# Products with block-diagonal inverses as 32x32 diagonal tiles on compact blocks

### What does this kernel compute?

```python
def step(state, ts):
    q_t, k_t, v_t, g_t, b_t = ts
    state = state * g_t[..., None, None]
    kv_mem = jnp.einsum('bhk,bhkv->bhv', k_t, state)
    delta = b_t[..., None] * (v_t - kv_mem)
    state = state + jnp.einsum('bhk,bhv->bhkv', k_t, delta)
    o_t = jnp.einsum('bhk,bhkv->bhv', q_t, state)
    return (state, o_t)
_, core = lax.scan(step, state0, (qs, ks_, vs, ge, bs_))
...
core = core * (1.0 + norm_w)
core = core * jax.nn.silu(z)
return jnp.einsum('bsv,hv->bsh', core, W_out)
```

### Which lines change?

`xinv` and `a21` hold only the 32x32 blocks, each on its 32 partitions, with no zeros beside them. Each product of a 128x128 block-diagonal matrix becomes four products of 32x32 blocks, each on the tile of the array at row b*32 and column b*32. VectorE makes `a21` in one operation instead of four, the memsets of the zeros are gone, and the inverses still go through DRAM, in the same transfers with a contiguous 2 KB per partition at the destination. The waits of `solve` are merged: where a projection runs ahead of a group of products, the waits of that group (both value heads at once) stand before the last matmul of the projection, and the second part of the z projection is now issued from `solve`.

```diff
@@ -98,7 +98,7 @@
         a_diag = sb("a_diag", [P, 2, REP, QUADS, HALF])
         sub_x = sb("sub_x", [P, HALF // 2, HALF])
         sub_t = sb("sub_t", [P, HALF // 2, HALF])
-        xinv = sb("xinv", [P, PARTS, P])
+        xinv = sb("xinv", [P, PARTS, HALF])
         vt = sb("vt", [P, REP, 2, QUADS, DH])
         u2 = vt[:, :, 0]
         attn = sb("attn", [P, TILES, D])
@@ -110,7 +110,7 @@
         arena = sb("arena", [P, 4 * 2 * TOK], stack=steps)
         core = sb("core", [P, REP, TOK], stack=steps)
         osq = sb("osq", [P, REP, TOK], stack=steps)
-        a21 = [sb(f"a21{s}", [P, REP, QUADS, P], stack=steps) for s in range(2)]
+        a21 = [sb(f"a21{s}", [P, REP, QUADS, HALF], stack=steps) for s in range(2)]
         u1 = sb("u1", [P, REP, QUADS, DH], stack=steps)
         sub_a = sb("sub_a", [P, HALF, HALF], stack=steps)
 
@@ -327,10 +327,11 @@
                 sp.dma_start(scr_x.rearrange("b a g c t -> (b a g) (c t)"),
                              sub_x[:].rearrange("p c t -> p (c t)")).then_inc(s_xout, 16)
                 sp.wait_ge(s_xout, at["x_out"])
-                sp.wait_ge(s_xfree, at["x_out"])
+                if n.at_least(1):
+                    sp.wait_ge(s_xfree, at["step"])
                 for b in range(QB):
                     for par in range(2):
-                        sp.dma_start(xinv[b * HALF + par:(b + 1) * HALF:2, :, b * HALF:(b + 1) * HALF],
+                        sp.dma_start(xinv[b * HALF + par:(b + 1) * HALF:2],
                                      scr_x[b, par].rearrange("g c t -> c g t")).then_inc(s_xin, 16)
                 if last >= 1:
                     sp.dma_start(sub_x[:].rearrange("p c t -> p (c t)"), io["eye"]).then_inc(s_eye, 16)
@@ -355,9 +356,6 @@
 
         @block.gpsimd
         def _(pool):
-            nc.gpsimd.memset(xinv[:], 0.0).then_inc(s_xfree, 16)
-            for tile in (a21[0], a21[1]):
-                nc.gpsimd.memset(tile[:], 0.0).then_inc(s_zero, 1)
             nc.gpsimd.memset(sqsum[:], 0.0).then_inc(s_zero, 1)
 
             def split(n):
@@ -400,7 +398,7 @@
             for t in range(8):
                 nc.gpsimd.tensor_tensor(gtri[1][t], gate[:, t, HH:].unsqueeze(2).broadcast_to([P, HH, HALF]),
                                         upto.unsqueeze(1).broadcast_to([P, HH, HALF]), ALU.mult).then_inc(s_gtri, 1)
-            pool.wait_ge(s_zero, 3)
+            pool.wait_ge(s_zero, 1)
             schedule(pool, period)
             pool.wait_ge(s_sub, SUBS * NK)
             sum_squares(Step(NK - 2))
@@ -823,12 +821,8 @@
                 dec = decay[:, n.lin(1)]
                 if n.at_least(2):
                     dve.wait_ge(s_ay, n.lin(2, -2))
-                for b in range(QB):
-                    rows, cols = slice(b * HALF, (b + 1) * HALF), slice(b * HALF, (b + 1) * HALF)
-                    nc.vector.tensor_tensor(
-                        a21[n.slot][rows, :, :, cols],
-                        kq1v[rows, :, 1, HALF:].unsqueeze(1).broadcast_to([HALF, REP, QUADS, HALF]),
-                        dec[rows, :, :, HALF:2 * HALF], ALU.mult).then_inc(s_a21, 1)
+                nc.vector.tensor_tensor(a21[n.slot][:], kq1v[:, :, 1, HALF:].unsqueeze(1).broadcast_to([P, REP, QUADS, HALF]),
+                                        dec[:, :, :, HALF:2 * HALF], ALU.mult).then_inc(s_a21, 1)
 
             def p_blocks(n):
 
@@ -880,7 +874,6 @@
                 convolve(n, 1)
                 if not n.at_least(1):
                     finish_decays(n)
-                    dve.wait_ge(s_zero, 3)
                 convolve(n, 2)
                 if two is not None:
                     add_out(two, (0, 1))
@@ -1023,14 +1016,16 @@
                         ins = mm(out, later, tri[part // 2], start=True, stop=True)
                     ins.then_inc(s_diff, 1)
 
-            def exact(out, split, col, x_cols):
+            def exact(out, split, col, x_cols, ready=None):
 
                 terms = [(kc, a, b) for kc in range(KC) for a, b in ((0, x_hi), (0, x_lo), (1, x_hi))]
                 for k, (kc, a, x) in enumerate(terms):
+                    if ready is not None and k == len(terms) - 1:
+                        ready()
                     ins = mm(out, split[:, a, col(kc)], x[:, kc, x_cols], start=(k == 0), stop=(k == len(terms) - 1))
                 return ins
 
-            def project(n, units):
+            def project(n, units, ready=None):
 
                 if units[0] == 0:
                     pe.wait_ge(s_wlo, n.lin(1, 1))
@@ -1052,7 +1047,7 @@
                         else:
                             pe.wait_ge(s_ln, n.lin(1))
                     exact(conv_bank[u][:], w_split, lambda kc: slice((kc * CONV_BLKS + blk) * P, (kc * CONV_BLKS + blk + 1) * P),
-                          slice(h * BANK, (h + 1) * BANK)).then_inc(s_proj, 1)
+                          slice(h * BANK, (h + 1) * BANK), ready).then_inc(s_proj, 1)
 
             def sums(n):
 
@@ -1064,7 +1059,7 @@
                              tile_position=(0, b * HALF))
                 ins.then_inc(s_ss, 1)
 
-            def project_z(n, units, final=False):
+            def project_z(n, units, final=False, ready=None):
                 if units[0] == 0:
                     pe.wait_ge(s_zlo, n.lin(1, 1))
                 for u in units:
@@ -1080,7 +1075,7 @@
                     else:
                         pe.wait_ge(s_conv, n.lin(UNITS, UNITS + u + 5))
                     exact(z_bank[u][:], wz_split, lambda kc: slice((kc * REP + u // TH) * P, (kc * REP + u // TH + 1) * P),
-                          slice((u % TH) * BANK, (u % TH + 1) * BANK)).then_inc(s_z, 1)
+                          slice((u % TH) * BANK, (u % TH + 1) * BANK), ready if u == units[-1] else None).then_inc(s_z, 1)
 
             def keys_queries(n):
 
@@ -1110,32 +1105,54 @@
                                                   v[:, r, (2 * q + half) * P:(2 * q + half + 1) * P], ident)
                     ins.then_inc(s_vt, 1)
 
+            def diagonal(out, blocks, rows_of):
+
+                for q in range(QUADS):
+                    for b in range(QB):
+                        rows = slice(b * HALF, (b + 1) * HALF)
+                        ins = mm(out[rows, q * DH:(q + 1) * DH], blocks(rows, q), rows_of(rows, q),
+                                 start=True, stop=True, tile_position=(b * HALF, b * HALF))
+                return ins
+
             def solve(n, ahead=None):
 
-                pe.wait_ge(s_xin, n.lin(128, 128))
+                def inverses_ready():
+
+                    pe.wait_ge(s_xin, n.lin(128, 128))
+                    if n.at_least(1):
+                        pe.wait_ge(s_opa, n.lin(4, 4))
+                    pe.wait_ge(s_vtc, n.lin(4, 4))
+
+                def first_ready():
+
+                    pe.wait_ge(s_a21, n.lin(1, 1))
+                    pe.wait_ge(s_u1c, n.lin(2, 2))
+
+                def sides_ready():
+
+                    pe.wait_ge(s_r2, n.lin(2, 2))
+
+                if ahead is not None:
+                    project_z(n, (2, 3), ready=inverses_ready)
+                else:
+                    inverses_ready()
                 for r in range(REP):
-                    if n.at_least(1):
-                        pe.wait_ge(s_opa, n.lin(4, 4 + r - 1))
-                    pe.wait_ge(s_vtc, n.lin(4, 3 + r))
-                    for q in range(QUADS):
-                        ins = mm(sv[r][:, q * DH:(q + 1) * DH], xinv[:, r * QUADS + q], vt[:, r, 0, q], start=True, stop=True)
-                    ins.then_inc(s_u1, 1)
+                    diagonal(sv[r], lambda rows, q: xinv[rows, r * QUADS + q],
+                             lambda rows, q: vt[rows, r, 0, q]).then_inc(s_u1, 1)
                 if ahead is not None:
-                    project(ahead, (0,))
-                pe.wait_ge(s_a21, n.lin(4, 4))
+                    project(ahead, (0,), ready=first_ready)
+                else:
+                    first_ready()
                 for r in range(REP):
-                    pe.wait_ge(s_u1c, n.lin(2, r + 1))
-                    for q in range(QUADS):
-                        ins = mm(sv[r][:, q * DH:(q + 1) * DH], a21[n.slot][:, r, q], u1[:, r, q], start=True, stop=True)
-                    ins.then_inc(s_ay, 1)
+                    diagonal(sv[r], lambda rows, q: a21[n.slot][rows, r, q],
+                             lambda rows, q: u1[rows, r, q]).then_inc(s_ay, 1)
                 if ahead is not None:
-                    project(ahead, (1,))
+                    project(ahead, (1,), ready=sides_ready)
+                else:
+                    sides_ready()
                 for r in range(REP):
-                    pe.wait_ge(s_r2, n.lin(2, r + 1))
-                    for q in range(QUADS):
-                        ins = mm(sv[r][:, q * DH:(q + 1) * DH], xinv[:, REP * QUADS + r * QUADS + q], vt[:, r, 1, q],
-                                 start=True, stop=True)
-                    ins.then_inc(s_u2, 1)
```

(8 more changed lines are left out.)

### Where does the old version spend its time?

How to read it: one execution, slowest core, us unless ns; L and a number is a source line. 1 busy time by engine, 2 the same in 40 slices (tenths; PEclk the granted TensorE clock), 3 DMA queues, 4 the chain that set the end, 5 groups by cost and what they waited for, 6 DMA issues and landing times. The chain is left out here.

```text
span 824.4 us, 16998 instructions
## 1 busy us (share of the span) xinstructions
PE 725.2 (88%) x5330; PEld 586.2 (71%) x5330; DVE 654.0 (79%) x1236; ACT 507.0 (62%) x907; POOL 527.5 (64%) x1030
## 2 busy tenths in 40 slices
PE   5975899898989898989898989898989998772788
PEld 4544478777777777877787777777787877661368
DVE  4959859888888888888888888888888887348783
ACT  3676758484848485848585748575757575122661
POOL 3506768677777777777777786778686853693200
PEclk9999899999999999999999999999999999995979
DMA  3100020211112111202020202020302036100001
GB/s 104 56 0 27 18 74 23 70 28 65 41 49 56 34 42 47 65 25 68 22 56 33 57 33 79 11 65 25 85 5 65 2 86 235 33 0 0 2 0 52
DMA packets 54258, 37.80 MB, mean 46 GB/s; under 512 B 39120, under 2 KB 43472, under 8 KB 53840
## 3 DMA queue, kind: packets, MB, share of 16 engines
q1 hardware_dynamic: 54224, 37.38, 15.7%
HBM read 32.12 MB, written 5.24 MB: 45 GB/s over the span
## 5 line engine op out<-in xcount | busy, mean ns | idle before, releaser
L782 DVE SCALAR_TENSOR_TENSOR arena<-bank,w_tap,arena 128x504 f32<-128x504 f32 (+2 forms) x384 | 255.0, 727 | 28.1 <-ACT arena L497 25.3
L378 POOL TENSOR_TENSOR sub_t<-sub_a,sub_x 128x126 f32<-128x126 f32 (+22 forms) x476 | 176.1, 370 | 119.2 <-DVE sub_a L818 71.5
L380 POOL TENSOR_TENSOR sub_x<-sub_x,sub_t 128x126 f32<-128x126 f32 (+22 forms) x476 | 185.0, 389 | 37.3
L1030 PE MATMUL bank<-x_hi,w_split 128*128 128x512 f32 x512 | 189.9, 419 | 6.1 <-POOL w_split L366 3.8
L1030 PEld LDWEIGHTS bank<-x_hi,w_split 128*128 128x128 f32 x512 | 98.1, 192 | 41.1 <-DVE arena L782 14.3
L1179 PE MATMUL bank<-w_out,core 128*128 128x256 f32 x512 | 122.4, 388 | 3.1 <-DVE core L868 2.2
L497 ACT ACTIVATE arena<-bank,w_tap 128x512 f32<-128x512 f32 x128 | 85.9, 686 | 43.3 <-PE bank L1030 43.3
L1179 PEld LDWEIGHTS bank<-w_out,core 128*128 128x128 f32 x512 | 97.2, 193 | 19.2 <-DVE core L868 2.4
L1030 PE MATMUL bank<-x_lo,w_split 128*128 128x512 f32 x256 | 101.4, 396 | 0.0
L1030 PE MATMUL bank<-x_hi,wz_split 128*128 128x512 f32 x256 | 93.5, 417 | 7.5 <-DVE arena L782 6.8
L396 POOL TENSOR_TENSOR sqsum<-sqsum,osq 128x1024 f32<-128x1024 f32 x32 | 77.3, 2417 | 20.7 <-DVE sub_x L756 17.7
(11 more groups left out here) (153 smaller groups left out, 1424.1 us busy)
## 6 DMA issues: line engine op xcount, KB each, us to landing
w_raw<-in_w_qkv SPq DMA_DIRECT2D x16, 512.0 KB, 4.5
w_out<-in_w_out SPq DMA_DIRECT2D x16, 257.0 KB, 3.9
wz_raw<-in_w_z SPq DMA_DIRECT2D x16, 256.0 KB, 3.2
sub_x<-in_eye SPq DMA_DIRECT2D x16, 256.0 KB, 3.0
scr_x<-sub_x SPq DMA_DIRECT2D x16, 256.0 KB, 2.0
xinv<-scr_x SPq DMA_DIRECT2D x128, 32.0 KB, 2.2
arena<-in_w SPq DMA_DIRECT2D x2, 1024.0 KB, 5.0
attn<-in_x SPq DMA_DIRECT2D x2, 512.0 KB, 3.9
```

Source lines behind the costliest of these rows:

```text
L378: nc.gpsimd.tensor_tensor(sub_t[:, 0:c, 0:r], a_col, x_row, ALU.mult).then_inc(s_sub, 1)
L380: nc.gpsimd.tensor_tensor(sub_x[:, 0:c, s + 1:], sub_x[:, 0:c, s + 1:], sub_t[:, 0:c, 0:r], ALU.subtract).then_inc(s_sub, 1)
L782: ins = nc.vector.scalar_tensor_tensor(out, pre, w_tap[n.slot][:, blk * TAPS + tap:blk * TAPS + tap + 1], out, ALU.mult, ALU.add)
L1030: ins = mm(out, split[:, a, col(kc)], x[:, kc, x_cols], start=(k == 0), stop=(k == len(terms) - 1))
```

### How fast was the old version?

| | |
|---|---|
| time before, median of 3 runs | 828.31 us (828.22 to 829.82) |
| time of the profiled execution | 826.15 us, its span 824.4 us |
| TensorE busy | 725.2 us (88%), 5330 matmul instructions |
| VectorE busy | 654.0 us (79%) |
| ScalarE busy | 507.0 us (62%) |
| GpSimd busy | 527.5 us (64%) |
| mean granted TensorE clock | 0.959 of full speed |

### What was predicted before the run?

TensorE was taken to set the pace; 0.4 us from the earlier first product, 0.3 from the tiled groups and 0.2 from the waits made 0.9 us for each of about 15 steps, 14 us, so 814 us, range 801 to 825.

### What happened to the run time?

Slower: a run takes 1.4% more time than it did.

| | before | changed |
|---|---|---|
| time, median of 4 runs | 828.26 us (826.10 to 829.82) | 840.24 us (837.30 to 841.42) |
| time of the profiled execution | 826.15 us | 837.30 us |
| its span | 824.4 us | 835.5 us |
| TensorE matmul instructions | 5330 | 7634 |
| VectorE busy | 654.0 us | 628.8 us |

The ratio is 1.0141, with a 95% interval of 1.0106 to 1.0176: slower by 1.4%, where 1.7% faster had been forecast.

The account below looks back on a forecast made before the run.

Parts of the forecast that it names:

- VectorE's part: Ahead of the first product with the inverses: a21 in one operation of about 0.4 us, product about 0.4 us earlier per step.
- The size of the tiled groups: Three groups of products: 64 diagonal tiles at 26 to 28 ns, 1.7 us per group, gaining 0.3 us per step.
- the strongest way to slower: Groups of products: tiles overlap only in pairs, 3.5 us per group, 5 us more per step, near 890 us; slower 0.11.
- The waits: Projections: waits ahead of the last matmul instead of after it close small gaps, another 0.2 us per step.
- a forecast gain of 0.9 us per step: Sum over the earlier first product, the tiled groups and the waits, for about 15 steps: 14 us.

### Why was the prediction wrong?

**The main cause was not in the forecast: TensorE's loop body outgrew its instruction store, the memory that the engine takes its instructions from.** The sum had no term for it. Four small matmuls for one large one raised the body of the loop (two periods) from 1,270 to 1,845 instructions by the trace. Nine blocks of 16 KB were now fetched in every turn, where the kernel before had fetched one in a stretch of 428 us with five turns. After the jump back TensorE stood still for 2.3 to 2.8 us, and behind four of the five stalls it ran at half clock (1.2 instead of 2.4 GHz, granted share 0.61 over the 3.8 us behind one of them) for a while. The five turns cost 17.3 us; the 5.9 us that half clock had cost the kernel before went away; the difference is 11.4 us, against 12.0 us between the medians (840.24 and 828.26). The proof is the changed kernel with TensorE's loop written out, the same instructions and waits without the jump: 826.9 us instead of 840.2, and no stall at those places. The loop of the kernel before written out took 828.1 us, unchanged, so the jump alone costs nothing here. A body of 1,461 instructions (the lower blocks alone tiled) and one of 1,653 (the inverses alone tiled) each fetched one block in the same stretch and had no stall at the turns. The limit lies between 1,653 and 1,845 instructions for these bodies. The turns are half of the miss: of the 26 us between the forecast 814 and the measured 840.2, 13.4 went with them, and 12.9 stayed, for the reasons below.

The Trainium skill, "Runtime: NRT & Kernel Launch", section "Instruction fetch mechanics", says that instructions come in blocks of 16 KiB (256 of them), that TensorE's store holds 128 KiB (2048 of them), and that a taken branch whose target isn't held forces a fetch that the engine waits for. The traces agree with the blocks (1.15 MB in 70 packets) and with the wait. By the size alone the changed body would still fit, and measured it did not; by the section's 256 per block 1,845 instructions are an estimated 7.2 blocks, and nine were fetched per turn, so a loop that starts and ends inside blocks seems to need room for the whole of them. That last reading is not tested here. The section also says that the store is only two lines deep, 32 KiB; bodies of 1,270 to 1,653 instructions looped here with one block fetched in five turns, so for TensorE the measurement decides against that.

**VectorE's part was right.** The four operations for a21 were forecast to become one of about 0.4 us, and the first product to start about 0.4 us earlier. The one operation took 0.39 us instead of 1.73, and the product came 0.5 us earlier in its period.

**The size of the tiled groups was wrong.** I took 26 to 28 ns for one diagonal matmul, from the 24 ns of the keys and queries, and with it 1.7 us for a group, a gain of 0.3 us per step. It was 29.4 ns, 1.88 us for each group. The three groups together went from 5.35 to 5.64 us (1.77, 1.70 and 1.88 before, so the third did not change), and the two projections between them from 1.48 to 1.59 us each. The sign changed: 0.5 us lost per step, not 0.3 gained. With the products of the lower blocks alone as tiles an undisturbed period took 40.05 to 40.27 us, with all three 40.41 to 40.67: tiling the two products with the inverses cost 0.4 us by itself. The tiles do overlap: the strongest way to slower that I named, 3.5 us for a group, did not happen. They only save nothing, because each group then has four times the instructions. What sets the 29.4 ns no run separates. The Trainium skill, "TensorEngine Tiling (Array Packing)", section "Instruction Overhead", gives each matmul an overhead of about 60 cycles; at 2.4 GHz that is an estimated 25 ns, and the 24 and 29.4 ns of these traces lie near it.

**The waits were misjudged.** I said that a wait ahead of the last matmul of a projection closes gaps, 0.2 us per step. At the two waits where TensorE does not stall, moving them behind it changed nothing: with either placement the projection takes 1.59 us. Where it does stall, the matmul that was held back (0.39 us, 527.98 to 528.37 in the changed kernel, where 0.23 had been forecast) had to be done after the stall instead of in it. Put behind again, in the kernel with TensorE's loop written out, the waits made a period 0.35 us shorter and the kernel 817.0 instead of 826.9 us (on two chips, where the kernel before took 828.7 and 827.9); 3.4 us of that are two half-clock stretches that did not come.

**The clock was missing from the sum in both directions.** The kernel before lost 1.4 to 1.5 us in four of 13 periods to half clock after its stall of 2.35 to 2.5 us. Without tiling a21 but with the merged waits and the tiled inverses, the stall was 3.1 to 3.3 us, 12 of 13 periods had half clock behind it, and the kernel took 876.0 us, 5.8% more than before. With stalls of 1.4 to 1.6 us (loop written out, waits behind) no period had it. Of the 11.7 us by which that kernel, the best of these (817.0 us), beats the one before on its chip (828.7), about half (5.9 us) is the half clock that did not come, and most of the rest is 0.33 us in each of 15 periods.

So of a forecast gain of 0.9 us per step, 0.5 came and 0.5 was given back, and the turns of the loop then made the kernel slower.

### What carries over to other kernels?

When a change multiplies the instructions of one engine, count that engine's loop body before and after, and look at the instruction queue inside the loop: a handful of fetches in all means it is kept, a fixed number per turn means it is reloaded behind every jump, and writing out that engine's loop alone was the test and the cure here. Splitting a product into small tiles that overlap pays only if it saves time per group, not per matmul. When an engine must stall, leave no work of its own behind the wait, and price a longer stall with the slower clock that may follow it.

### What did the runs show of the hardware that I had not expected?

- TensorE looped over a body of 1,653 instructions with one block fetched in 428 us, and over one of 1,845 with nine 16 KB blocks per turn and a stall of 2.3 to 2.8 us at the jump. Straight-line code of the same kernel fetched 36 to 37 blocks in 428 us with no such stall.
- The profile ascribed that stall to a VectorE write that had ended before TensorE fell idle.
- Four 32x32 diagonal tiles that write one bank overlap: 64 fp32 instructions of 128 columns in 1.88 us, against 16 whole ones in 1.70 to 1.88. At the 106 ns of a whole one they would take an estimated 6.8 us one after another.
- With stalls of 2.35 to 2.5 us four periods of 13 had a half-clock stretch, with stalls 0.8 us longer (3.1 to 3.3 us) 12 of 13 had one. The link is not strict: with stalls of 1.65 to 1.83 us there were two such periods of 13 in one kernel and four in another, and why they fell there stays open.
